# One 4 MB weight transfer in place of four of 1 MB at the end of a mixture-of-experts kernel, and the scatter put earlier

### What is the reference?

```python
for e in range(NUM_EXPERTS):
    h = jax.nn.relu(jnp.einsum('bsd,fd->bsf', x, w1[e]))
    y = jnp.einsum('bsf,df->bsd', h, w2[e])
    out = out + combine[..., e, None] * y
```

### Which lines change?

SyncE waits once, for the use that the fourth transfer waited for, and issues one transfer of four slots with one semaphore. TensorE waits for that semaphore ahead of its four first-half blocks. The scatter of the first half now comes before the first piece of the second half. Work and bytes are the same.

```diff
-        first_in = [sem(f"first_in{c}") for c in range(CT)]
+        first_in = sem("first_in")
...
             def last_unit(used, w):
 
-                for i in range(CT):
-                    sp_.wait_ge(chunk_used, used(W1C + i - RING + 1))
-                    sp_.dma_start(slot(ring_slot(W1C + i)), w2_d[LAST, UNITS - 1, :, CHUNK * i:CHUNK * (i + 1)]).then_inc(
-                        first_in[i], 16)
+                sp_.wait_ge(chunk_used, used(W1C + CT - RING))
+                sp_.dma_start(slot(ring_slot(W1C), CT), w2_d[LAST, UNITS - 1, :, 0:CHUNK * CT]).then_inc(first_in, 16)
...
             def ending(n, slots, scatter):
 
+                pe.wait_ge(first_in, 16)
                 for c in range(CT):
-                    pe.wait_ge(first_in[c], 16)
...
+                scatter(0)
                 strip_rows(0)
-                scatter(0)
                 strip_rows(1)
                 strip_scatter(0)
                 strip_rows(2)
```

### What did one profiled run look like?

The page is one execution under the profiler, slowest core; times in us unless marked ns, Lnnn a source line. Parts: engine busy times, 40 slices in busy tenths (PEclk is TensorE's granted clock), DMA queues, the critical chain, the costliest instruction groups (busy, mean ns, idle before and its releaser), DMA issues.

```text
span 705.9 us, 8591 instructions
## 1 busy us (share of the span) xinstructions
PE 445.9 (63%) x3888; PEld 164.6 (23%) x3888; DVE 94.0 (13%) x233; ACT 55.5 (8%) x136; POOL 6.2 (1%) x10
## 2 busy tenths in 40 slices
PE   4999885992566554555456656565455556665566
PEld 2556554230112111121112111121112111211111
DVE  8715605200000000000000000000000000000000
ACT  3123322000000000000000000000000000000001
POOL 2000000000000000000000000000000000000000
PEclk9999996997777877877777777787787777778798
DMA  8999999999999999999999999999999999999997
GB/s 337 425 427 422 426 426 414 370 469 416 428 453 421 423 442 442 420 431 457 416 435 442 428 420 435 453 420 435 446 423 435 438 435 420 435 449 420 425 412 279
DMA packets 10845, 299.06 MB, mean 424 GB/s; under 512 B 1587, under 2 KB 1779, under 8 KB 2244
## 3 DMA queue, kind: packets, MB, share of 16 engines
q1 hardware_dynamic: 10272, 298.49, 98.6%
q10 hardware_dynamic: 518, 0.19, 0.1%
q0 software_dynamic: 32, 0.04, 0.0%
HBM read 298.32 MB, written 0.39 MB: 423 GB/s over the span
## 4 chain that ended last, share of the span: by engine, by line
DMA 58%; PE 38%; DVE 1%; ACT 1%; issue 1%; ACTq 0%; DVEq 0%
DMA ring<-in_w 54%; PE bank L1029 18%; PE bank L809 11%; DMA ring<-in_w_end 4%; PE bank L1015 2%; PE bank L991 2%; DMA etw<-in_etw 1%; PE bank L954 1%; PE bank L928 1%; PE bank L821 1%; PE bank L917 0%; PE bank L838 0%; PE bank L886 0%; PE bank L812 0%; PE bank L905 0%
## 5 line engine op out<-in xcount | busy, mean ns | idle before, releaser
L991 PE MATMUL bank<-ring,xT 128*32 128x512 f32 x1024 | 141.1, 713 | 102.9 <-DMA ring<-in_w 102.5
L1029 PE MATMUL bank<-ring,qk 128*32 128x512 f32 x960 | 134.6, 711 | 106.2 <-DMA ring<-in_w 105.4
L991 PEld LDWEIGHTS bank<-ring,xT 128*32 128x32 f32 x1024 | 34.7, 129 | 207.7 <-DMA ring<-in_w 114.5
L1029 PEld LDWEIGHTS bank<-ring,qk 128*32 128x32 f32 x960 | 34.5, 128 | 193.8 <-issue 192.7
L809 PE MATMUL bank<-ring,qk 128*32 128x256 f32 x576 | 44.0, 390 | 3.0 <-ACT qk L414 2.3
L812 PE MATMUL bank<-ring,qk 128*32 128x256 f32 x192 | 44.0, 390 | 0.0
L1015 PE MATMUL bank<-x_s,sc 128*96 128x512 f32 x62 | 35.0, 647 | 12.2 <-DVE x_s L776 11.4
L765 DVE COPY qk<-bank 128x512 f32<-128x512 f32 x14 | 9.7, 691 | 233.3 <-PE bank L1003 233.3
L776 DVE COPY x_s<-bank 128x512 f32<-128x512 f32 x14 | 9.7, 691 | 225.1 <-PE bank L1029 225.1
L456 ACT ACTIVATE qk<-bank 128x512 f32<-128x512 f32 x16 | 9.6, 597 | 332.7 <-PE bank L991 332.7
L809 PE MATMUL bank<-ring,xT 128*32 128x256 f32 x432 | 34.1, 396 | 0.0
(11 more groups left out here) (188 smaller groups left out, 185.5 us busy)
## 6 DMA issues: line engine op xcount, KB each, us to landing
ring<-in_w SPq DMA_DIRECT2D x16, 2048.0 KB, 20.0
ring<-in_gnn_w SPq DMA_DIRECT2D x12, 2048.0 KB, 29.8
ring<-in_w SPq DMA_DIRECT2D x2, 4096.0 KB, 27.1
ring<-in_gnn_w SPq DMA_DIRECT2D x4, 1024.0 KB, 10.5
ring<-in_w SPq DMA_DIRECT2D x4, 1024.0 KB, 21.4
ring<-in_w_end SPq DMA_DIRECT2D x3, 1024.0 KB, 27.0
ring<-in_w_end SPq DMA_DIRECT2D x2, 512.0 KB, 27.2
ring<-in_w SPq DMA_DIRECT2D x26, 28.9
```

What stands on the lines that cost most here:

```text
L991: last = mm(ps_h[SLOTS * j:SLOTS * (j + 1), :], xg[:, k, :], w[:, HALF * j:HALF * (j + 1)], start=(k == 0), stop=(k == W1C - 1))
L1029: last = mm(ps_y[d][SLOTS * j:SLOTS * (j + 1), :], h_T[:, P * c + SLOTS * j:P * c + SLOTS * (j + 1)], w[:, j, :], start=(c == 0), stop=(c ...
```

### How fast was the old version?

| What | Value |
|---|---|
| Median of 3 executions | 707.67 us (707.07 to 708.85) |
| Profiled execution: own time | 707.7 us |
| Its span in the trace | 705.9 us |
| Mean granted clock of TensorE, share of full | 0.811 |
| PE busy | 445.9 us (63%) |
| HBM read | 298.32 MB, 423 GB/s over the span |
| DMA share of the chain that ended last | 58% |
| PE share of that chain | 38% |

### Faster or slower?

The edit hardly moved the run time (+0.19%).

| | Before | After |
|---|---|---|
| Median of 20 executions | 707.22 us (706.64 to 709.62) | 708.75 us (707.88 to 710.98) |
| Ratio, 95% interval | 1 | 1.0019 (1.0012 to 1.0026) |
| Profiled execution: own time / span | 707.7 / 705.9 us | 709.72 / 707.9 us |
| Mean granted clock | 0.811 | 0.802 |
| DMA packets | 10845 | 10413 |

The change makes the kernel slower by 0.19%, 1.3 us by the ratio; the two medians are 1.5 us apart. The profiled execution of after is 1.0 us above its kernel's median, so its trace shows somewhat more than the ordinary loss.

The account below looks back on a forecast made before the run. TensorE was taken to finish the run: first half ends at 696.7, then copy 0.65, scatter 1.1 and two strip pieces of 0.97 give 700.4 against 699.02. That 1.4 us on 707.67 made about 709.0 us, range 706.8 to 711.2.

Parts of the forecast that it names:

- The landing of the 4 MB: First-half weights of the last unit: the single transfer, behind the same bytes, was expected whole at about 690.8 us.
- The four blocks: First output half: all start at 690.8 us, at 1.2 GHz until about 695 to 696, ending at about 696.7.
- The order of the scatter: After the first half: scatter ahead recovers nothing by itself; its 2.02 us become 1.1 only through the higher clock.
- the copy of the half: Between the four blocks and the scatter: a serial term of 0.65 us with its gap.
- What bounds the end: End of the kernel before: TensorE finishes the run; from 693.22 us the chain of waits holds no transfer.
- The way to the other side: Last unit at 2.4 GHz: half ends 694.4, strips 698.0, last piece near 700.5 sets the end; about 706.6 us.
- The total: Whole kernel: 1.4 us late against 707.67 us, making 709.0 us, between 706.8 and 711.2.

### Why the kernel became 1.3 us slower, and where the prediction held

**The main cause.** With one semaphore for 4 MB, none of the four matmul blocks of the first output half can start before the last byte, at 690.8 us. They then stand in one line in front of all that is left, and TensorE, coming out of waits for weights, does them at 1.2 GHz: 6.5 us, against 3.6 us at 2.4 GHz. That pushes TensorE's serial work past the landing of the last weights, at about 700.5 us, which sets the end of the kernel before when its clock stays full. Three runs carry this. With the scatter of the first half put ahead and nothing else changed, the kernel was at 1.0000 (0.9989 to 1.0011) of before. With the four waits put together on top of that, and the four separate transfers left alone, it was at 1.0028 (1.0015 to 1.0041): the full loss. With useless matmuls in TensorE's two gaps of the full change, the clock stayed full and the kernel was at 0.9997 (0.9986 to 1.0008): no loss, with the same late start. How much of the loss needs the new order of the scatter as well stays open: with the single transfer and the old order the kernel was at 1.0006 (0.9994 to 1.0017).

**The landing of the 4 MB: right.** The prediction had it at 690.8 us and TensorE began at 690.82. The larger transfer neither sped up nor delayed the stream: counted from TensorE's start on the w2 blocks of the unit ahead, it landed after 29.0 us, and four separate ones after 29.2 us. The Trainium skill, "DMA: Bandwidth & Descriptors", section "Bandwidth", lists 341 GB/s for a transfer of 1 MB and 425 for one of 16 MB, both issued from GpSimd. By that, fewer and larger transfers should have gained. The traces here do not show it for SyncE's queue, which is never empty: stretches of 2 us between 690 and 696 us moved 408 to 434 GB/s in the kernel before and 414 to 426 in the one after.

**The four blocks: right in mechanism, too small in size against the trace.** The prediction let the low clock last until 695 or 696 us, so that the first half ended at 696.7. The clock came back at about 696.6 and the half ended at 697.37: 6.55 us in place of 5.9. The stretch that it was read from did say 6 us from work to full clock; a shorter one, 4 us, had been averaged in. The wait itself came out otherwise: the prediction had TensorE idle for almost 5 us, from 685.85 to 690.8, but the second half of the w1 blocks met the low clock as well and took 6.30 us (3.64 us in the first profile of the kernel before), so the wait was only 2.14 us. The clock fell all the same. The size differs between executions: with only the waits put together, in an execution of 707.9 us, the blocks took 5.37 us. The Trainium skill, "TensorE: Matmul & The Clock Gate", section "HAM oscillation — how this bites in real kernels", describes a wait for the next weights after which the tile starts at the low clock. The trace of the single transfer with the old order agrees: after 4.79 us without work the blocks began at a granted clock of 0.50 and took 6.23 us.

**The order of the scatter: only half seen.** The prediction said that putting the scatter ahead recovers nothing, and no gain is seen: with that edit alone the kernel was at 1.0000 (0.9989 to 1.0011). But its sum carried the copy of the half as a plain term (0.65 us) without naming that the old order hides it. From the blocks' end to the second strip piece's end the new order takes 3.66 us and the old one, with the single transfer, 2.94. So 0.72 us of the loss in the traces belongs to the order, in company with the late blocks. The times allow it (1.0019 with the new order, 1.0006 with the old) and do not prove it, as the two intervals overlap. Whether the single transfer alone is a loss at all is not settled.

**What bounds the end: this step failed.** The prediction held that TensorE finishes the run of the kernel before, as its chain of waits had no transfer after 693.22 us. That was true of that one execution, in which the clock fell near the end. A second profile of the same kernel had a full clock there and a last strip piece that waited 0.60 us for its transfer. From the w2 blocks of the unit ahead to the end of the span (called the tail below) it took 43.7 us in place of 44.5. At a full clock the end of the kernel before is the last landing plus about 4.5 us. Against that end the trace of after is 2.5 us late (a tail of 46.2 us), and against the first profile only 1.7.

**The way to the other side: not seen.** The prediction gave 706.6 us, 1.1 us under its reference of 707.67, if the clock held. Held by useless matmuls, the full change took 706.97 us, at 0.9997 (0.9986 to 1.0008) of before, and the kernel before, treated likewise, 706.91 us, at 0.9995 (0.9985 to 1.0005). In both the last piece waits for its transfer, by 0.24 and 0.58 us. The bound was the right one, but an undisturbed execution of the kernel before ends by it too, so there was nothing to gain.

**The total: 709.0 us against 708.75, in part by luck.** The sum added 1.4 us to 707.67, the median of three executions; over 20 executions the kernel before took 707.22, so the reference was 0.45 us too high, and the measured difference is 1.3 us by the ratio, 1.5 by the medians. Inside the 1.4 us the profiled executions show two terms off in opposite ways: the blocks were put 0.65 us too short, and the end of before was taken from an execution with 0.8 us of low clock in its tail. How far the two cancel in an ordinary execution no trace shows: the traces show a loss of 1.7 or 2.5 us, more than the medians do, and the profiled execution of after was 1.0 us over its median.

### What carries over to other kernels?

Merging transfers whose consumers can start one by one saved nothing here, where the queue behind them was full, and it turned work that was hidden under the stream into a serial line at its end. Near the end of a kernel, keep the granularity fine, and put independent work into the gap in which a copy runs. Before summing a tail of a few microseconds, look at two executions: half or full clock in it can change which engine ends the run.

### What did the runs show of the hardware?

The clock fell after short waits too. In the profiled execution of after, TensorE did the second half of w1 at 1.2 GHz for most of 6.30 us and had a clock of 1.00 again from about 686.4. It was then without work for 0.73 us ahead of the transposes and from 688.7 us on; the clock fell at about 689.8, and the blocks found 0.50 at 690.82:

```profile
686.00:688.00 2.00, 1.29 (x12) 0.20 (x4) 0.00 (x0) 0.60 (x1) 0.00 (x0) 0.90 1.14 492
688.00:690.00 2.00, 0.66 (x4) 0.42 (x4) 0.69 (x1) 0.00 (x0) 0.00 (x0) 0.95 0.75 315
```

The time from the first block to the full clock differed from run to run: about 5.8 us here, about 5.2 us with the single transfer and the old order, about 3.5 us with the waits put together. Matmuls of no use kept the clock full through the last unit in the traces of both kernels that had them: three (2.84 us) in each of the two gaps of the full change, and three (2.84 us), one and one (1.13 us each) in those of the kernel before.
